# A decoder layer with routed experts: the front of the feed forward in another order on four engines

## What was changed

The change edits the order of calls on TensorE, ScalarE, VectorE and GpSimd, and adds an argument to `moments`: the gate's product of another chunk can stand between the two steps of a norm's statistics. The set of calls is the same before and after. Shared parts of chunks 0 and 1 stand between the steps of chunks 2 and 3; `scatter(0, 5..7)` stands ahead of `scatter(1, 1)`.

```diff
 TensorE
             shared_up(0, 2)
+            shared_down(0, 1)
             mix(2)
             turn_n(3)
-            shared_down(0, 1)
+            shared_gate(1, 0)
+            shared_down(0, 2)
             mix(3)
             turn_x2(2)
-            shared_gate(1, 0)
+            shared_up(1, 0)
             route(2)
-            shared_up(1, 0)
             shared_gate(1, 1)
-            shared_down(0, 2)
+            shared_up(1, 1)
+            turn_x2(3)
             count(2)
-            turn_x2(3)
             route(3)
-            shared_up(1, 1)
+            shared_down(1, 0)
             shared_gate(1, 2)
+            count(3)
             shared_up(1, 2)
-            count(3)
-            shared_down(1, 0)
+            shared_down(1, 1)
             total()
             shared_gate(2, 0)
-            shared_down(1, 1)
+            shared_down(1, 2)
+            shared_up(2, 0)
             shared_gate(2, 1)
-            shared_up(2, 0)
-            shared_down(1, 2)
             shared_up(2, 1)
 ScalarE
             silu(0, 1)
+            hid_up(0, 1)
             norm_n(2)
             scale_n(2)
+            raise_x2(1)
+            silu(0, 2)
             norm_n(3)
-            hid_up(0, 1)
-            raise_x2(1)
+            hid_up(0, 2)
             scale_n(3)
-            silu(0, 2)
-            hid_up(0, 2)
+            silu(1, 0)
             norm_x2(2)
             copy_x2T(2)
-            silu(1, 0)
             expo(2)
+            hid_up(1, 0)
             norm_x2(3)
             copy_x2T(3)
+            expo(3)
             silu(1, 1)
-            hid_up(1, 0)
-            expo(3)
             hid_up(1, 1)
+            silu(1, 2)
             raise_x2(2)
-            silu(1, 2)
 VectorE
-            def moments(srcs, buffers, stats_sem, mv_sem, neg_sem, n):
+            def moments(srcs, buffers, stats_sem, mv_sem, neg_sem, n, gated_between=None):
                 mv, _, _, neg, _ = buffers
                 for t in range(CH):
                     last = nc.vector.bn_stats(bn[t], srcs(t))
                 last.then_inc(stats_sem, 1)
+                if gated_between is not None:
+                    gate_n(gated_between)
                 dve.wait_ge(stats_sem, n)
...
+            gated_up(0, 1)
             place(1)
-            gated_up(0, 1)
+            hid_down(0, 1)
             moments_o(3)
             gate_n(2)
-            hid_down(0, 1)
-            moments_h(2)
-            gate_n(3)
+            lower_x2(1)
             gated_up(0, 2)
             hid_down(0, 2)
-            lower_x2(1)
+            moments_h(2, 3)
+            evict(0)
             moments_h(3)
             top(2)
+            gated_up(1, 0)
             rank(2)
+            hid_down(1, 0)
             place(2)
-            gated_up(1, 0)
-            evict(0)
             top(3)
-            hid_down(1, 0)
+            rank(3)
             gated_up(1, 1)
-            rank(3)
             place(3)
+            hid_down(1, 1)
             lower_x2(2)
             gated_up(1, 2)
-            hid_down(1, 1)
             layout()
 GpSimd
             scatter(0, 4)
             rstd_o(3)
-            scatter(1, 1)
-            scatter(1, 2)
-            scatter(1, 3)
-            scatter(1, 4)
-            rstd_h(2)
-            scatter(1, 5)
-            scatter(1, 6)
-            scatter(1, 7)
-            rstd_h(3)
             scatter(0, 5)
             scatter(0, 6)
             scatter(0, 7)
+            scatter(1, 1)
+            scatter(1, 2)
+            rstd_h(2)
+            scatter(1, 3)
+            scatter(1, 4)
+            scatter(1, 5)
+            rstd_h(3)
+            scatter(1, 6)
+            scatter(1, 7)
             scatter(2, 0)
```

More of the change, by code:

```diff
@@ L1851, in gate_n, with moments_h @@
                 nc.vector.tensor_tensor(turned[f % 2], turned[f % 2], gateT[:, f * CH * D:(f + 1) * CH * D], ALU.mult).then_inc(wy_ready, 1)
-            def moments_h(f):
+            def moments_h(f, gated_between=None):
                 dve.wait_ge(mixed, f + 1)
@@ L1859, in moments_h @@
                 wait(dve, h_bias, f)
-                moments(lambda t: y[f % 2][:, t * D:(t + 1) * D], norm_h, h_stats, h_mv, h_neg, f + 1)
+                moments(lambda t: y[f % 2][:, t * D:(t + 1) * D], norm_h, h_stats, h_mv, h_neg, f + 1, gated_between)
             def top(f):
```

## The program it belongs to

```python
# x: 32 x 64 tokens of D = 256
Y = (O - mu) / sqrt(var + GN_EPS) * gn_gamma + gn_beta
x = layernorm(x + (relu(x @ wg_w) * Y) @ wo_w)

# feed forward: 352 shared columns, 8 experts of 176 columns, each token takes two experts
shared_out = (silu(x @ Wsg.T) * (x @ Wsu.T)) @ Wsd.T
scores = softmax(x @ Wr.T)
topk_scores, topk_idx = top_k(scores, 2)
routed_out = sum of topk_scores * ((silu(x @ Wg[e].T) * (x @ Wu[e].T)) @ Wd[e].T)
x = layernorm(x + routed_out + shared_out)
```

## Where the time went without the edit

| what | value |
|---|---|
| median of three runs | 917.12 us |
| the profiled execution | 913.42 us, span 911.6 us |
| TensorE busy over the span | 854.8 us (94%) |
| feed forward begins | about 685 us |
| shared parts and routing of chunks 0 to 3 | about 713 to 790 us |
| first matmuls on a routed block | 795.56 us |
| waits of TensorE between 700 and 796 us, all releasers | 10.9 us |

### One profiled run, no edit

The page is one execution under the profiler, slowest core; times in us unless marked ns, Lnnn a source line. Parts: engine busy times, 40 slices in busy tenths (PEclk is TensorE's granted clock), DMA queues, the critical chain, the costliest instruction groups (busy, mean ns, idle before and its releaser), DMA issues. The chain is left out here.

```text
span 911.6 us, 19061 instructions
## 1 busy us (share of the span) xinstructions
PE 854.8 (94%) x5841; PEld 713.6 (78%) x5847; DVE 592.8 (65%) x1519; ACT 548.5 (60%) x1964; POOL 593.5 (65%) x777
## 2 busy tenths in 40 slices
PE   2989999999999999999999999997989978899994
PEld 1767888888888888888888888886775667699982
DVE  5786667677676676676766666764374668555546
ACT  0556666676767666766677667665344656266643
POOL 3088787878787878778787878784061277334433
PEclk9999999999999999999999999999999899999998
DMA  9760202022022021120220210602630012234436
GB/s 314 278 191 8 55 11 65 12 52 64 0 64 58 6 64 32 31 64 0 64 58 6 64 48 15 138 15 94 154 108 1 6 53 82 89 101 128 129 126 210
DMA packets 56960, 69.65 MB, mean 76 GB/s; under 512 B 5702, under 2 KB 51446, under 8 KB 56022
## 3 DMA queue, kind: packets, MB, share of 16 engines
q1 hardware_dynamic: 50070, 58.23, 22.7%
q0 software_dynamic: 3472, 9.35, 2.8%
q10 hardware_dynamic: 3376, 1.54, 0.6%
HBM read 37.61 MB, written 31.50 MB: 76 GB/s over the span
## 5 line engine op out<-in xcount | busy, mean ns | idle before, releaser
L633 PE MATMUL psum<-w_split,x_parts 128*128 128x512 f32 x1152 | 297.4, 403 | 0.9 <-DVE w_split L784 0.6
L633 PEld LDWEIGHTS psum<-w_split,x_parts 128*128 128x128 f32 x1152 | 209.0, 190 | 39.9 <-DVE w_split L784 1.2
L909 POOL TENSOR_TENSOR arena<-arena,rot_s 128x256 f32<-128x256 f32 x128 | 159.1, 1263 | 97.4 <-issue 63.4
L771 ACT ACTIVATE arena<-arena 128x128 f32<-128x128 f32 x512 | 151.6, 299 | 28.2 <-DVE arena L863 22.8
L920 POOL TENSOR_TENSOR stats<-stats 128x8 f32<-128x8 f32 x64 | 127.8, 1997 | 5.0
L924 POOL TENSOR_TENSOR arena<-arena,stats 128x1024 f32<-128x1024 f32 x64 | 121.5, 1899 | 5.0
L664 PE MATMUL psum<-wo,arena 128*128 128x256 f32 x512 | 121.3, 380 | 1.4 <-ACT arena L764 1.4
L749 ACT ACTIVATE arena<-psum 64x128 f32<-64x128 f32 x256 | 69.6, 272 | 71.4 <-PE psum L681 69.2
L664 PEld LDWEIGHTS psum<-wo,arena 128*128 128x128 f32 x512 | 92.3, 190 | 11.7 <-ACT arena L764 1.8
L771 ACT ACTIVATION_READ_ACCUMULATOR arena<-arena 128x1 f32 x512 | 96.9, 189 | 0.0
L808 DVE TENSOR_TENSOR arena<-arena 128x512 f32<-128x512 f32 x64 | 44.3, 692 | 66.0 <-POOL arena L909 66.0
(11 more groups left out here) (279 smaller groups left out, 1668.5 us busy)
## 6 DMA issues: line engine op xcount, KB each, us to landing
routed_rows<-wds_raw SPq DMA_DIRECT2D x17, 1032.0 KB, 7.3
arena<-routed_rows SPq DMA_DIRECT2D x39, 129.0 KB, 2.3
x<-in_x SPq DMA_DIRECT2D x1, 2048.0 KB, 9.1
wo<-in_Wo SPq DMA_DIRECT2D x1, 2048.0 KB, 16.1
arena<-in_Wq SPq DMA_DIRECT2D x1, 2048.0 KB, 20.8
arena<-in_Wlk SPq DMA_DIRECT2D x1, 2048.0 KB, 17.3
arena<-in_Wlv SPq DMA_DIRECT2D x1, 2048.0 KB, 7.7
cw_scratch<-x SPq DMA_DIRECT2D x8, 256.0 KB, 3.3
```

The costliest lines, as they stand in the source:

```text
L633: last = nc.tensor.matmul(bank[:, :], xs[:, k, :], w_split[:, i, part, k, g * GW:(g + 1) * GW], start=n == 0, stop=n == 5)
L771: last = nc.scalar.activation(squares[:, h * HD:(h + 1) * HD], qk_b[:, h * HD:(h + 1) * HD], ACT.Square, accum_out=ss[:, h:h + 1])
L909: last = nc.gpsimd.tensor_tensor(halves(part[:, i]), halves(src[:, i, :, 0:ROT])[:, :, ::-1, :], mem["rot_s"][:, i, :].rearrange("p (a b) ...
```

## On the chip

The edit hardly moved the run time (+0.36%).

The changed kernel took 917.93 us (median of 22 runs, 913.22 to 922.32), the kernel before in the same comparison 914.61 us (22 runs, 910.31 to 921.33). The ratio is 1.0036, 95% interval 1.002 to 1.0052: slower by about 3.3 us, where 1.8 us faster was forecast. The profiled execution after (913.22 us, span 911.4 us) is the fastest of its kernel's 22 and about as long as the one before, so the two profiled spans don't show the loss. It shows inside the front, measured from a common point: the first transposes of `turn_n(2)` began at 735.54 us before and 730.92 us after, and `shared_gate(3, 0)`, the last shared part ahead of the routed experts, at 792.53 us and 792.33 us. That stretch grew from 57.0 to 61.4 us. The lead of 4.6 us with which it starts is no gain of the change. 3.1 us of it were there when the feed forward began (685.29 against 682.23 us), ahead of any edited line.

A forecast was written before the change was run, and what follows sets the result against it. Two chains bound the front: TensorE's shared parts (to 790.1 us) and GpSimd's scatters (to 785.9 us, then the load). Saving 1.35 us behind the turn and perhaps 0.5 us of scatters, 1.5 to 2 us, gave 915.3 us, 80% range 909.5 to 919.5.

The forecast's parts named there:

- by a walk through the four lists, TensorE finishes the shared parts of chunk 2 some 4 to 6 us earlier: TensorE's list in the front: with waits filled by moved calls, chunk 2's shared parts end some 4 to 6 us earlier.
- 3.6 us ahead of `mix`: TensorE's waits ahead of `mix`, in two pieces: to be filled with a down product (1.4 us) and a gate part (1.5 us).
- the waits for transposes: Later TensorE waits for transposes and splits in the front: the change was to fill part of them; no separate size given.
- the scatters bound the front, so TensorE loses most of what it saved in front of the first routed block: End of front: 16 GpSimd scatters (24.5 us) hardly move, first routed block lands near 790 us, TensorE waits there.
- the split of chunk 3 ready long before it is wanted: VectorE's split of chunk 3, end of front: to be ready early, removing TensorE's 1.35 us wait behind the first block's turn.
- the 1.5 to 2 us that were forecast for the whole: Whole kernel's gain, at the front's end: 1.35 us behind the turn and perhaps 0.5 us of scatter chain, or 0.2%.
- The forecast's way to the slower side: Ahead of routed blocks: TensorE idles 4 to 5 us, clock falls, first blocks at half speed some 4 us; 919.5 us.

## Looking back

### Why the forecast of a gain was wrong

**Main cause.** The change moved the last down product of chunk 1, `shared_down(1, 2)`, ahead of two halves of chunk 2 (`shared_up(2, 0)` and `shared_gate(2, 1)`, 2.8 us of matmuls that need nothing from it). The product's input is written by VectorE's `hid_down(1, 2)`, which stands behind the layout of the routed blocks, 13 operations and 3.9 us (768.30 to 772.17 us in the trace after). TensorE stood still for 3.44 us. With that one call put back behind the two halves, and everything else of the change kept, the kernel took 912.61 us instead of 917.93 us, and its ratio to the kernel before went from 1.0036 to 0.998 (intervals 1.002 to 1.0052 and 0.9955 to 1.0005; each ratio is to the kernel before in the same comparison, 914.61 us and 915.05 us). Moving `hid_down(1, 2)` ahead of the layout on VectorE did the same from the other side: 913.85 us, ratio 0.9983. The exchange made alone on the kernel before cost 0.7% (921.97 us against 915.05 us). So the rest of the reordering saves a little, and this one wait takes more than that.

**The clock is the smaller part.** In the profiled run after, the granted clock fell from 1.00 to 0.50 about 1 us behind the wait, and 24 matmuls took 6.88 us. With 56 small matmuls in the gap the clock stayed up, they took 5.92 us, and the stretch from chunk 2's first gate to chunk 3's was 1.74 us shorter (22.75 us against 24.49 us; 19.91 us with the product put back, so the wait itself was 2.8 us). That is one profiled run of each, and the one with the small matmuls lost the clock again at chunk 3's gate (4.62 us instead of 3.06 us); over 12 runs that kernel's 916.49 us (ratio 1.0023, interval 0.9996 to 1.005) can't be told from the change's own time. So the size of this part in the mean stays open, and a wait doesn't always bring it: with the exchange alone the clock stayed at 1.00 behind a wait of 2.78 us. What stands is the wait itself: with it taken away, the spans multiplied by their mean granted clock, which leaves most of the clock's part out, came 2.8 and 3.2 us shorter in the mean of 12 runs.

**Step: by a walk through the four lists, TensorE finishes the shared parts of chunk 2 some 4 to 6 us earlier. Wrong.** They ended 4.4 us later: from the first transposes of `turn_n(2)` it took TensorE 54.6 us to their end before and 59.0 us after. The walk counted the waits that the new fillers remove (3.6 us ahead of `mix`, and they did go) and not the ones that the moved calls bring; the waits for transposes, which it meant to fill in part, grew too (`turn_x2`, from 0.3 to 2.1 us). All waits of TensorE between 700 and 800 us went from 10.9 to 13.5 us. A call moved forward was taken as work that is ready; for `shared_down(1, 2)` it wasn't, because its input stands behind the whole of `layout` in VectorE's list, and the forecast has no term for that. The rows that told it were in the trace of before (the first operation of `layout` and `hid_down(1, 2)` on VectorE, the two halves of chunk 2 and `shared_down(1, 2)` on TensorE):

```profile
772.97 0.28 DVE L1916 TENSOR_TENSOR arena<-psum,rot_c 128x128 f32<-128x128 f32 x1
...
776.77 0.69 DVE L1949 TENSOR_TENSOR x_parts<-arena,ffn_parts 96x512 fp32r<-96x512 f32 x1
```

```profile
774.71 2.94 PE L1458 MATMUL psum<-ffn_parts,w_split 128*128 128x512 f32 x12
777.51 0.39 PE L1499 MATMUL psum<-w_split,ffn_parts 96*128 96x256 f32 x1
```

The input was ready at 777.46 us and the product began at 777.51 us without a wait: the 2.8 us of halves of chunk 2 ahead of it covered the time.

The section "Architectural detail: the array is 16× 32×32, not 1× 128×128" of the page "TensorE: Matmul & The Clock Gate" of the Trainium skill says that VectorE works its queue strictly in order; the traces agree, as `hid_down(1, 2)` began 0.04 us after `layout` ended when it stood behind it, and before `layout` when the list had it first.

**Step: the scatters bound the front, so TensorE loses most of what it saved in front of the first routed block. Not what happened.** The scatter chain did move little, as forecast (about 0.5 us): counted from `turn_n(2)`, the last scatter came 1.0 us earlier and the first block's load 1.4 us earlier. But TensorE came late, not early. It turned the first block at 789.72 us with no wait, 7 us after that block's load was started at 782.68 us. The forecast also had the split of chunk 3 ready long before it is wanted. It was not: VectorE makes it right behind the eviction of chunk 2, which needs TensorE's last down product of chunk 2, so 2.0 us of wait stood there before (0.66 and 1.35 us, around the turn of the first block) and 2.23 us after.

**The size of the gain that was there.** Without the bad exchange the rest of the reordering gave ratios of 0.9980 and 0.9983, about 1.6 to 1.8 us under the kernel before. The intervals reach 1.0005 and 1.0007, so in the time that gain is likely and not shown. With the clock's part left out it is clear of the noise: span times mean clock was 898.2 and 897.8 us (standard errors 0.3 us) against 900.2 us (0.2 us) before. That it matches the 1.5 to 2 us that were forecast for the whole is luck. The forecast took them from the end of the front, 1.35 us of wait for the split and 0.5 us of the scatters, and that wait stayed. They came from TensorE's waits in its own list: in the stretch from `turn_n(2)` to chunk 3's first gate it stood still for 8.9 us before and for 7.5 and 7.4 us in the two kernels without the bad exchange. It is luck too that the measured 917.93 us lies inside the stated range (909.5 to 919.5 us): the forecast started from 917.12 us, the median of three runs of the kernel before, and 22 runs of it gave 914.61 us.

**The forecast's way to the slower side.** It had a long idle in front of the routed block and the clock at 0.50 behind it for some 4 us. That the clock can fall behind an idle was right; the place was not. No such idle was there, the wait stood 17 us earlier, at the down product, and in the profiled run the clock cost 1.7 us behind it.

### What to carry to other kernels

When a list is reordered by hand, each call that moves forward needs its input's time looked up on the engine that makes it, with everything that stands ahead of it in that engine's list; a filler is only one if it is ready. A product that waits for another engine belongs behind the work that needs nothing from that engine, and the same slip can be mended from either side. And where two chains end nearly together, check in the new order which of them is late before counting a saving as lost to the other.

### What the runs showed of the hardware

The place at which TensorE's clock falls wasn't fixed by the longest wait. In the changed kernel's profiled run it fell behind the 3.44 us wait. In the profiled runs of the two kernels without that wait (one with `shared_down(1, 2)` put back, one with `hid_down(1, 2)` ahead of `layout`), and of the one with small matmuls in it, it fell at about 760 us instead. And in the kernel before with the exchange alone it stayed at 1.00 behind a wait of 2.78 us. The stretches of the kernel with `shared_down(1, 2)` put back (bounds and length; busy time of TensorE, weight loads, VectorE, ScalarE, GpSimd; granted clock; share and rate of the DMA):

```profile
758.00:760.00 2.00, 1.00 (x13) 0.89 (x11) 1.33 (x8) 1.02 (x1) 0.16 (x1) 0.93 0.00 0
760.00:762.00 2.00, 2.00 (x11) 2.00 (x11) 0.08 (x1) 0.00 (x0) 1.42 (x3) 0.50 0.12 39
762.00:764.00 2.00, 1.77 (x9) 1.63 (x10) 0.38 (x2) 0.18 (x1) 1.51 (x2) 0.50 0.29 101
764.00:766.00 2.00, 2.00 (x11) 2.00 (x10) 1.75 (x6) 1.93 (x3) 1.60 (x3) 0.50 0.36 130
```

Ahead of it stand only a wait of 0.84 us at `turn_x2(3)` and one of 1.00 us at `route(3)`, with transposes and matmuls of 8 columns between them. The changed kernel had the same two waits (0.85 and 1.00 us) in its profiled run and kept its clock there. The section "A second HAM failure mode: psum-queue depth-cycling" of the page "TensorE: Matmul & The Clock Gate" of the Trainium skill tells of clock swings from many short idles between groups of matmuls, which these rows would fit; why one run falls there and another doesn't, no run here settles.

Over the 22 runs of the changed kernel the mean clock lay between 0.979 and 0.990 and the time between 922.32 and 913.22 us, the lowest clock with the longest time and the highest with the shortest. The times have a standard deviation of 2.4 us, the spans times their mean clock one of 0.8 us, so most of the spread of this kernel's runs goes with the clock.
